# Input root mean square in two halves of the tokens, and two weight loads moved behind the others

## What was changed

The root mean square of the input is taken in two halves of 8 tiles, each with its own mean, root, inverse root and products. On VectorE the network's first scaling moves ahead of the sums, and its second reciprocal and scaling ahead of the second half's inverse root; on ScalarE and TensorE the second network step moves ahead of the token transposes. `ow` goes to SyncE's queue behind `wv`, `wu` behind `obs`, and `wv`, `wu` and `ow` get semaphores of their own.

```diff
@@ -163,7 +163,9 @@
         s_x = [sem(f"s_xin{c}") for c in range(CHUNKS)]
         s_cst = sem("s_cst")
         s_mixw = sem("s_mixw")
-        s_uvw = sem("s_uvw")
+        s_wv = sem("s_wv")
+        s_wu = sem("s_wu")
+        s_ow = sem("s_ow")
         s_rpew = sem("s_rpew")
         s_obs = sem("s_obs")
         s_attw = sem("s_attw")
@@ -365,10 +367,11 @@
                 t = slice(c * CT, (c + 1) * CT)
                 sp.dma_start(x1[:, t, :].rearrange("p w c -> p (w c)"),
                              xcv[:, :, t, :].rearrange("h b w c -> h b (w c)")).then_inc(s_xc[c], 16)
-            sp.dma_start(wv_sb[:, :], wv).then_inc(s_uvw, 16)
-            sp.dma_start(wu_sb[:, :], wu).then_inc(s_uvw, 16)
+            sp.dma_start(wv_sb[:, :], wv).then_inc(s_wv, 16)
+            sp.dma_start(ow_sb[:, :, :], ow.rearrange("n i o -> i n o")).then_inc(s_ow, 16)
             sp.dma_start(ob_sb[:, :, :].rearrange("p a c -> p (a c)"),
                          obs.unsqueeze(0).to_broadcast([P, 2 * D1])).then_inc(s_obs, 16)
+            sp.dma_start(wu_sb[:, :], wu).then_inc(s_wu, 16)
             sp.wait_ge(s_xn, 1)
             sp.dma_start(row[:, :, :], rows.unsqueeze(0).to_broadcast([P, ROWS, C])).then_inc(s_mixw, 16)
             sp.dma_start(wo_sb[:, :, :], wo).then_inc(s_mixw, 16)
@@ -443,7 +446,6 @@
             act.dma_start(cst[:, :], consts).then_inc(s_cst, 16)
             act.dma_start(vec[:, :], vecs).then_inc(s_cst, 16)
             act.dma_start(lw_sb[:, :, :, :], lw.rearrange("n l i o -> i n l o")).then_inc(s_rpew, 16)
-            act.dma_start(ow_sb[:, :, :], ow.rearrange("n i o -> i n o")).then_inc(s_rpew, 16)
             act.wait_ge(s_cst, 32)
 
             def rpe_root(i):
@@ -497,14 +499,21 @@
                 act.activation(conv_view(a, k), conv_psum(a, k, ring_bank("product", m)[:, :]), ACT.Copy).then_inc(s_conv[m % 2], 1)
 
             rpe_root(0)
-            for c in range(CHUNKS):
-                squared(c)
-            act.wait_ge(s_rms, 1)
-            act.activation(rstd[:, :], mv[:, :, 1], ACT.Sqrt, bias=cst[:, K_EPS:K_EPS + 1]).then_inc(s_rms_root, 1)
+            def input_root(half):
+                act.wait_ge(s_rms, half + 1)
+                t = slice(half * 2 * CT, (half + 1) * 2 * CT)
+                act.activation(rstd[:, t], mv[:, t, 1], ACT.Sqrt, bias=cst[:, K_EPS:K_EPS + 1]).then_inc(s_rms_root, 1)
+
+            squared(0)
+            squared(1)
             rpe_square(1)
+            input_root(0)
+            squared(2)
+            squared(3)
+            rpe_root(1)
+            input_root(1)
             transposed(0)
             transposed(1)
-            rpe_root(1)
             transposed(2)
             transposed(3)
             rpe_square(2)
@@ -652,7 +661,7 @@
                 pe.matmul(rpe_mean[:, 0:2 * SHIFTS], mean_w[:, :], rsq[:, :, :], start=True, stop=True).then_inc(s_rpe_mean, 1)
                 pe.wait_ge(s_rpe_x, 2 * i + 2)
                 if i == 0:
-                    pe.wait_ge(s_rpew, 32)
+                    pe.wait_ge(s_rpew, 16)
                 if i < LAYERS:
                     for a in range(2):
                         mm = pe.matmul(rpe_lin[:, a * SHIFTS:(a + 1) * SHIFTS], lw_sb[:, a, i, :], ry[:, a, :],
@@ -662,6 +671,7 @@
             def tap_coefficients():
 
                 pe.wait_ge(s_rpe_x, 2 * LAYERS + 3)
+                pe.wait_ge(s_ow, 16)
                 for a in range(2):
                     for k in range(PIECES):
                         mm = pe.matmul(rpe_lin[k * SHIFTS:(k + 1) * SHIFTS, a * D1:(a + 1) * D1], ry[:, a, :], ow_sb[:, a, :],
@@ -671,7 +681,7 @@
             def value(n):
 
                 if n == 0:
-                    pe.wait_ge(s_uvw, 32)
+                    pe.wait_ge(s_wv, 16)
                     pe.wait_ge(s_row1, 1)
                 if n < 8:
                     pe.wait_ge(s_tpe, n // 2 + 1)
@@ -689,6 +699,8 @@
             def gates(k):
 
                 pe.wait_ge(*emptied(*RING[RING.index(("gates", k)) - 4]))
+                if k == 0:
+                    pe.wait_ge(s_wu, 16)
                 to = ring_bank("gates", k)
                 if k < 4:
                     mm = pe.matmul(to[:, :], wu_sb[:, 0:P], xT[0:C, k * 512:(k + 1) * 512], start=True, stop=True)
@@ -799,9 +811,9 @@
                 mm.then_inc(s_tp, 1)
 
             rpe_step(0)
+            rpe_step(1)
             turn_x(0)
             turn_x(1)
-            rpe_step(1)
             turn_x(2)
             turn_x(3)
             value(0)
@@ -1086,19 +1098,28 @@
                 dve.wait_ge(s_sq, c + 1)
                 return nc.vector.tensor_reduce(mv[:, t, 0], xn[:, t, :], AX_X, ALU.add)
 
-            for c in range(CHUNKS - 1):
-                summed(c)
-            then(summed(CHUNKS - 1))
-            nc.vector.tensor_scalar(mv[:, :, 1], mv[:, :, 0], 1.0 / C, None, ALU.mult).then_inc(s_rms, 1)
-            dve.wait_ge(s_rms_root, 1)
-            inverse_root(rstd[:, :], newton[:, :], mv[:, :, 1], RMS_EPS)
+            def mean_square(half):
+                t = slice(half * 2 * CT, (half + 1) * 2 * CT)
+                summed(2 * half)
+                then(summed(2 * half + 1))
+                nc.vector.tensor_scalar(mv[:, t, 1], mv[:, t, 0], 1.0 / C, None, ALU.mult).then_inc(s_rms, 1)
+
+            def normalised(half):
+                t = slice(half * 2 * CT, (half + 1) * 2 * CT)
+                dve.wait_ge(s_rms_root, half + 1)
+                inverse_root(rstd[:, t], newton[:, t], mv[:, t, 1], RMS_EPS)
+                for c in range(2 * half, 2 * half + 2):
+                    t = slice(c * CT, (c + 1) * CT)
+                    nc.vector.tensor_tensor(xn[:, t, :], x1[:, t, :], rstd[:, t].unsqueeze(2).to_broadcast([P, CT, C]),
+                                            ALU.mult).then_inc(s_xn, 1)
+
             rpe_scaled(0)
-            for c in range(CHUNKS):
-                t = slice(c * CT, (c + 1) * CT)
-                nc.vector.tensor_tensor(xn[:, t, :], x1[:, t, :], rstd[:, t].unsqueeze(2).to_broadcast([P, CT, C]),
-                                        ALU.mult).then_inc(s_xn, 1)
+            mean_square(0)
+            normalised(0)
+            mean_square(1)
             rpe_inverse(1)
             rpe_scaled(1)
+            normalised(1)
 
             def by_rows(c):
```

## What the kernel has to compute

```python
def srms(x):
    return x * jax.lax.rsqrt(jnp.mean(x * x, axis=-1, keepdims=True) + EPS)

def rpe_forward(pos, pw, pb, lw, lb, ow, ob):        # the position network, for two axes
    x = jax.nn.relu(pos @ pw + pb)
    for i in range(lw.shape[0]):                     # 3 layers
        x = jax.nn.relu(srms(x)) @ lw[i] + lb[i]
    return jax.nn.relu(srms(x)) @ ow + ob
...
xn = srms(x)
u = jax.nn.silu(xn @ Wu + bu)
v = jax.nn.silu(xn @ Wv + bv)
out = tno_apply(v, a_h, -3) + tno_apply(v, a_w, -2)  # a_h, a_w from rpe_forward
out = (u * out) @ Wo + bo + x
```

## Baseline

| | |
|---|---|
| median of 3 runs | 222.49 us (222.05 to 223.93) |
| profiled execution, its own time | 224.53 us |
| its span in the profile | 222.7 us, 6384 instructions |
| PE (TensorE matmul) busy | 193.3 us, 87% |
| DVE (VectorE) busy | 139.1 us, 62% |
| ACT (ScalarE) busy | 102.1 us, 46% |

### One profiled run, no edit

The page is one execution under the profiler, slowest core; times in us unless marked ns, Lnnn a source line. Parts: engine busy times, 40 slices in busy tenths (PEclk is TensorE's granted clock), DMA queues, the critical chain, the costliest instruction groups (busy, mean ns, idle before and its releaser), DMA issues.

```text
span 222.7 us, 6384 instructions
## 1 busy us (share of the span) xinstructions
PE 193.3 (87%) x2560; PEld 153.0 (69%) x2560; DVE 139.1 (62%) x647; ACT 102.1 (46%) x192; POOL 72.4 (33%) x77
## 2 busy tenths in 40 slices
PE   0249999979997998998898998989898787999994
PEld 0249798969765845787686886878787564647773
DVE  1465816661549987579597777879596989361111
ACT  2334496616776024263354453434344345636530
POOL 6032085000000005176675354536455351501000
PEclk9999999996999999999999999999999969999998
DMA  6729500000000000000000000000000000000112
GB/s 166 171 39 318 217 0 1 0 3 0 0 3 0 0 3 0 4 3 0 3 3 4 4 0 6 1 3 4 3 3 4 3 0 4 0 0 3 35 35 71
DMA packets 7184, 6.24 MB, mean 28 GB/s; under 512 B 4642, under 2 KB 6915, under 8 KB 7027
## 3 DMA queue, kind: packets, MB, share of 16 engines
q1 hardware_dynamic: 5586, 4.57, 7.1%
q10 hardware_dynamic: 1344, 0.77, 1.4%
q0 software_dynamic: 224, 0.49, 0.7%
HBM read 5.05 MB, written 0.79 MB: 26 GB/s over the span
## 4 chain that ended last, share of the span: by engine, by line
PE 69%; DVE 17%; ACT 5%; DMA 3%; issue 3%; SPq 1%; DVEq 0%
PE bank L914 8%; PE bank L901 7%; PE bank L648 6%; DVE shown L1244 5%; PE pair L886 5%; PE bank L1011 5%; PE bank L1021 5%; PE bank L930 5%; DVE den L1265 4%; DMA x<-in_x 3%; PE bank L742 3%; PE pair L875 3%; PE pair L742 3%; PE bank L713 2%; PE bank L686 2%
## 5 line engine op out<-in xcount | busy, mean ns | idle before, releaser
L419 POOL TENSOR_TENSOR shown<-shown,nm 128x512 f32<-128x512 f32 x48 | 49.4, 1041 | 95.2 <-DVE nm L1244 94.6
L1244 DVE CUSTOM_DVE_ANT_0 shown<-bank,bias_sb 128x128 f32<-128x128 f32 x192 | 43.2, 285 | 18.4 <-PE bank L901 10.1
L567 ACT ACTIVATE prob<-bank 128x512 f32<-128x512 f32 x48 | 28.5, 596 | 40.9 <-PE bank L914 40.9
L914 PE MATMUL bank<-cst,shown 128*128 128x128 f32 x192 | 32.1, 291 | 0.0
L914 PEld LDWEIGHTS bank<-cst,shown 128*128 128x128 f32 x192 | 21.0, 144 | 4.2 <-issue 0.5
L930 PE MATMUL bank<-prob,vaug 128*32 128x32 f32 (+1 forms) x1152 | 21.6, 209 | 1.1 <-ACT prob L567 1.1
L930 PEld LDWEIGHTS bank<-prob,vaug 128*32 128x32 f32 x1152 | 15.0, 112 | 9.5 <-ACT prob L567 3.5
L901 PE MATMUL bank<-kc,qm 32*128 32x128 f32 x384 | 18.7, 283 | 2.1 <-DVE nm L1244 2.1
L901 PEld LDWEIGHTS bank<-kc,qm 32*128 32x128 f32 x384 | 15.6, 186 | 5.0 <-DVE nm L1244 2.2
L1265 DVE RECIPROCAL den<-pair 128x128 f32<-128x128 f32 x16 | 15.2, 953 | 1.4 <-PE pair L945 1.4
L1244 DVE DVE_READ_ACCUMULATOR2_ANT nm<- 128x1 f32 x192 | 15.6, 81 | 0.0
(11 more groups left out here) (141 smaller groups left out, 334.1 us busy)
## 6 DMA issues: line engine op xcount, KB each, us to landing
bias_sb<-in_bias SPq DMA_DIRECT2D x1, 1536.0 KB, 9.1
x<-in_x SPq DMA_DIRECT2D x4, 192.0 KB, 5.1
x_sb<-in_x SPq DMA_DIRECT2D x4, 192.0 KB, 4.5
out<-x SPq DMA_DIRECT2D x4, 192.0 KB, 2.1
vaug<-in_lw ACTq DMA_DIRECT2D x1, 384.0 KB, 5.8
w_sb<-in_w POOLq DMA_DIRECT2D x2, 144.0 KB, 6.0
vaug<-in_ow ACTq DMA_DIRECT2D x1, 192.0 KB, 7.0
ob_sb<-in_obs SPq DMA_DIRECT2D x1, 192.0 KB, 7.9
```

Of the source, the lines that this page charges most:

```text
L419: nc.gpsimd.tensor_tensor(shown[u % 3][:, :, :], shown[u % 3][:, :, :], nm[u % 3][:, :].unsqueeze(2).to_broadcast([P, HALF, P]), ALU.subtr ...
L567: act.activation(prob[u % 3][:, :, :, :].rearrange("p h i q -> p (h i q)"), p_t[u % 2][:, :], ACT.Exp).then_inc(p_done, 1)
L914: mm = pe.transpose(p_t[u % 2][:, h * P:(h + 1) * P], shown[u % 3][:, h, :], ident)
L1244: last = nc.vector.tensor_tensor_reduce(shown[u % 3][:, h, :], p_s[u % 3][:, h * P:(h + 1) * P], bias_sb[:, g, f * HALF + h, :], 1.0, LEAS ...
```

## A guess before measuring

The prediction took the VectorE chain in the first 19 us, before TensorE becomes the limit, as what the change acts on; gains and costs netted between 0.5 us gained and 0.5 us lost, giving 222.3 us, range 221.0 to 223.6.

## On the chip

New time over old: 1.0248, so slower.

The changed kernel takes 229.13 us (median of 4, 227.32 to 230.99), the kernel before 223.0 us beside it (median of 4). The ratio is 1.0248, 95% interval 1.0135 to 1.0361: slower, by 1.4 to 3.6%. Ratios leave out executions like the profiled one here (230.99 us, span 229.2 us), whose mean granted clock was lower than in the others (0.977 against 0.985), while medians are of all. What follows is read from the first 40 us of the profiled execution, where the granted clock reads 1.00 as it did before.

The account below looks back on a forecast made before the run.

Parts of the forecast that it names:

- The third chunk's transposes start near 16.9, as before, and the fourth's end at about 18.8, as before: Token transposes on TensorE: the second half's would start and end when they did before, last end 18.83 us before.
- The chain on VectorE: Scalings, sums, roots and products: from 8.5 us, first half ready at 12.8, second half's products ending at about 17.3 us.
- so nearly nothing reaches the value products: Start of TensorE's value products: the change would move it by between 0.5 us gained and 0.5 us lost.
- The way to slower that was named: Layer weights land near 9.3 us, not 7.44; everything behind shifts 1.9 us, about 224.4 us; slower by over 1%: 0.05.
- the network's lead: Network over 2 us ahead, but unused: its next square on ScalarE stands behind the fourth transpose's eviction.

## Afterwards

### Why the prediction was wrong

The main cause of the measured 2.5% is an idle stretch of TensorE that the change opens between the transposes of the first and the second half of the tokens, at 15.8 to 18.1 us, while the engine is still at its lower clock level. The value products behind it then take 0.35 us a record instead of 0.18 until about 31 us, which costs about 4.1 of the 5.3 us by which the seventh value product is late; the other 1.25 us is the later first product. These 5.3 us are 2.4% of the time before. Filling the stretch with nine transposes of the identity brought the changed kernel to 1.002 of the time before (0.998 to 1.006). A wait that opens a stretch of 1.03 us in the kernel before, without any of the change, made it 1.026 of its time (1.013 to 1.038).

Point by point:

- "The third chunk's transposes start near 16.9, as before, and the fourth's end at about 18.8, as before" failed, by 1.2 us. They began at 18.14. The chain on VectorE was costed about rightly, 8.5 us measured against 8.8, but its start was not: the layer weights were taken to land at 7.44 us as before, and landed at about 8.8, 7.2 us after their issue instead of 5.8. The network's first product began at 8.94 us, only 0.4 sooner than before, and its first scaling at 10.08 and not 8.5, so the first half of the tokens was normalised at 14.3 instead of 12.8. The second half's two products ended at 18.55 instead of 17.3.
- The step that failed, and that decided the sign, was "so nearly nothing reaches the value products", between 0.5 us gained and 0.5 us lost; the seventh value product came 5.3 us later. The step took the durations of TensorE's records as fixed and asked only when each could start. But in the changed kernel the first two chunks' transposes ended at 15.8 us and the next could not begin before VectorE's second inverse root. The network's second step, which used to stand between them, had been moved ahead and no longer filled the place. By the forecast's own times the first two chunks' transposes would have run from about 12.4 to 14.3 us and the third's begun near 16.9, so an idle stretch of some 2.6 us lay in the sum unseen. It has a price of its own, which the forecast put at nothing: the 4.1 us of slow records.
- The way to slower that was named, layer weights landing late and shifting everything behind them by up to 1.9 us, did happen (8.8 instead of 7.44), but it can explain only the 1.25 us, about a quarter of the loss. Why they landed late is open: with the output weights put back behind the layer weights, in the changed kernel, these still landed at 8.4 us; the slow records were the same, and the kernel took 1.013 of the time before (1.001 to 1.025, from two executions).
- That the network's lead would not be used was right: its third squares on ScalarE began at 20.61, behind the eviction of the fourth chunk's transposes, as forecast, and 1.25 us later than before. The lead itself was 1.5 us (second scaling at 15.92 instead of 17.42) and not over 2.
- The halving costs through the idle time it leaves, and the moved loads show no loss of their own. With the network's second step put back, 0.51 us of idle time remained, the records were as slow, and the kernel took 1.018 of the time before (1.010 to 1.026). With these 0.51 us filled too it took 1.003 (0.998 to 1.008). The moved loads alone took 0.996 (0.990 to 1.003).

That the slow records are the lower clock level is read from durations: all forms slow down together. A transpose of 128 columns takes 0.24 us in the changed kernel and 0.14 with the stretch filled, a record of a value product 0.35 against 0.18, while DMA traffic is alike (368 and, before, 373 GB/s in 20 to 25 us). The profile's granted clock reads 1.00 in both kernels there, so no row shows the level itself. By the Trainium skill (TensorE: Matmul & The Clock Gate, Part 1: The HAM clock gate) the array's default state is the lower clock, 1.2 GHz, and activity releases it to 2.4 GHz. The ratio of 1.9 between the value products' durations agrees with two levels a factor of two apart.

### What to carry to other kernels

While TensorE is still slow at the start of a kernel, look at its idle time as well as at when its inputs come: here half a microsecond between two chunks of transposes, in the changed kernel with the network's second step put back, cost nearly 4 us in the records behind it (10.9 us instead of 7.05 from the first value product to the seventh). Before moving work of another chain off TensorE's early stretch, ask what fills the place it leaves; a few matmuls without a use of their own are cheap there (nine transposes, 2.1 us of TensorE's idle time, brought the seventh value product from 31.00 back to 26.22 us, against 25.67 before). A record's duration read in one trace goes with the clock level it had there: the same value product's record took 0.18 or 0.35 us.

### What the runs showed of the hardware

- In the kernel before, TensorE worked without a break from 14.04 us and its records became fast at about 20 us. With an idle stretch of 0.51, 1.03 or 2.31 us in front of the second half's transposes, they became fast only at 30 to 31 us, although TensorE was busy for 5.00 of 5.00 and 6.00 of 6.00 us in the stretches 20 to 25 and 25 to 31 us of the changed kernel. Why the rise took ten more microseconds of such work is open; no run tested it.
- With nine transposes of the identity in the changed kernel, TensorE did nothing but transposes from 14.01 to 17.87 us, at 0.24 us each, and after 0.38 us of idle time the next ones took 0.14. So its records also turned fast behind transposes alone.
- The layer weights (384 KB), on ScalarE's queue, landed 5.8 and 5.6 us after their issue in the two kernels with the loads of before, and 6.9 to 7.3 us in the five with the output weights on SyncE's queue. The Trainium skill (DMA: Bandwidth & Descriptors, Queues, rings and completion order) says that each DMA engine takes turns between the queues that have work for it. Whether the turns are the reason here was not tried, and in the one run with the output weights back behind the layer weights the landing was 6.8 us.
